# The second relational table kept as two float32r parts, and the fp32 product that makes it

### What does this kernel compute?

```python
N, E, D, R = 6250, 100000, 256, 8        # nodes, edges sorted by dst, width, relations
xn = layernorm(x)
h = xn
for l in range(2):                       # relational graph layers
    W = einsum('rb,bio->rio', coeffs[l], bases[l])          # 30 bases
    table = einsum('ni,rio->rno', h, W)                     # all nodes, all relations
    agg = segment_sum(table[edge_type, src] / deg[dst], dst)
    new = agg + h @ self_loops[l]
    h = relu(new) if l == 0 else new
x = x + h + linear_attention(xn)         # 8 heads, elu + 1 features
x = x + expert_ffn(layernorm(x))         # router argmax over 32 experts
```

### Which lines change?

The second table's rows become 512 wide: a float32r-rounded high part and the remainder. A gather of that table moves 2 KB a row instead of 1 KB, the ring for it holds 8 groups instead of 16, the one-hot is float32r, and one float32r product of 512 columns replaces one fp32 product of 256; VectorE then adds the two halves. In the first layer the rows and weights are no longer split: one fp32 product makes the table chunk, ScalarE copies it rounded, VectorE subtracts to get the low part, and four stores a block write it.

```diff
-RG = 16
+RG = (16, 8)
...
-        self.table = [dram(f"table{l}", (NP * R, D), F32) for l in range(2)]
+        self.table = [dram(f"table{l}", (NP * R, (1 + l) * D), F32) for l in range(2)]
...
-        self.width = D + 1 if l == 0 else D
-        self.ring = s.sb("ring", [P, RG, TPG, ROW])
+        self.rg = RG[l]
+        self.row = D if l == 0 else 2 * D
+        self.width = D + 1 if l == 0 else 2 * D
+        self.ring = s.sb("ring", [P, self.rg, TPG, ROW if l == 0 else 2 * D])
...
-        self.oh = s.sb("oh", [P, HALF, TPG // HALF, P])
+        self.oh = s.sb("oh", [P, HALF, TPG // HALF, P], F32 if l == 0 else F32R)
+        self.tiles = self.ring if l == 0 else self.ring[:, :, :, :].bitcast(F32R)
...
-                eng.indirect_dma_start(self.ring[:, q % RG, t, 0:D], None, self.g.table[self.l][:, :],
+                eng.indirect_dma_start(self.ring[:, q % rg, t, 0:self.row], None, self.g.table[self.l][:, :],
...
-                                          self.ring[:, ds(q & (RG - 1), 1), t, 0:self.width].rearrange("p o n -> p (o n)"),
+                                          self.tiles[:, ds(q & (self.rg - 1), 1), t, 0:self.width].rearrange("p o n -> p (o n)"),
...
+            def rows_low(lo, hi):
+                for n in range(lo, hi):
+                    reach(eng, hi_ok)
+                    V.tensor_tensor(rows[:, n, :, 1, :].bitcast(F32R), pm[:, n, 0:CW].rearrange("p (r d) -> p r d", d=D),
+                                    rows[:, n, :, 0, :], ALU.subtract).then_inc(lo_ok, 1)
+
             def step(b, k, prev):
                 agg.onehots(eng, b, seq)
+                if b > 1:
+                    rows_low(EARLY, NC)
                 if prev:
-                    low_part(1 - k)
                     keys(1 - k)
                 finish(b)
                 front(k)
-                if b == NB - 1:
-                    low_part(k)
+                if prev:
+                    rows_low(0, EARLY if b < NB - 1 else NC)
...
-                x, w = (high[:, k, :, :], low[:, k, :, :]), (whigh, wlow)
                 for n in range(NC):
                     for h in range(H2):
-                        for i, j in ((0, 0), (0, 1), (1, 0)):
-                            mm = nc.tensor.matmul(pm[:, n, 0:CW], x[i][:, h, :], w[j][:, h, n * CW:(n + 1) * CW],
-                                                  start=(h == i + j == 0), stop=(h == H2 - 1 and i == 1))
+                        mm = nc.tensor.matmul(pm[:, n, 0:CW], x1T[:, k, h, :], wr[:, h, n * CW:(n + 1) * CW],
+                                              start=(h == 0), stop=(h == H2 - 1))
                     mm.then_inc(chunk_ok, 1)
...
+            def store(b):
                 for n in range(NC):
+                    reach(eng, stored[n], 16)
                     reach(eng, chunk_ok)
...
+                    nc.scalar.copy(rows[:, n, :, 0, :].bitcast(F32R),
+                                   pm[:, n, 0:CW].rearrange("p (r d) -> p r d", d=D)).then_inc(hi_ok, 1)
+
+            def send(b, lo, hi):
+                for n in range(lo, hi):
+                    reach(eng, lo_ok)
+                    eng.dma_start(table_rows(g, 1, b)[:, n * 2 * CW:(n + 1) * 2 * CW],
+                                  rows[:, n, :, :, :].rearrange("p r i d -> p (r i d)")).then_inc(stored[n], 16)
...
-                    ins = V.tensor_tensor(xb[:, j, :], xb[:, j, :], bo[:, :], ALU.add)
+                    V.scalar_tensor_tensor(out=xb[:, j, :], in0=agg.pagg[:, j, 0:D], scalar=g.dinv[:, ds(n - 1, 1)],
+                                           in1=xb[:, j, :], op0=ALU.mult, op1=ALU.add)
+                    ins = V.scalar_tensor_tensor(out=xl[:, :], in0=agg.pagg[:, j, D:2 * D], scalar=g.dinv[:, ds(n - 1, 1)],
+                                                 in1=bo[:, :], op0=ALU.mult, op1=ALU.add)
...
```

More of the change, by code:

```diff
@@ L29 @@
 NTP = NG * TPG
-RG = 16
+RG = (16, 8)
+REUSED = NG - min(RG)
 FREE = 1
@@ L86, in __init__ @@
         self.bound = s.sb("bound", [1, P], I32)
-        self.reuse = s.sb("reuse", [1, NG - RG], I32)
+        self.reuse = s.sb("reuse", [1, REUSED], I32)
         self.iota = s.sb("iota", [P, P])
@@ L161, in startup @@
         bni = s.sb("bni", [P, NB + 1], I32)
-        uio = s.sb("uio", [1, NG - RG], I32)
-        ush = s.sb("ush", [1, NG - RG], I32)
+        uio = s.sb("uio", [1, REUSED], I32)
+        ush = s.sb("ush", [1, REUSED], I32)
         idi = s.sb("idi", [P, P], I32)
@@ L261, in _ @@
             eng.iota(b128i[:, :], [[1, 1]], base=0, channel_multiplier=P).then_inc(io, 1)
-            eng.iota(uio[:, :], [[1, NG - RG]], base=2, channel_multiplier=0).then_inc(io, 1)
+            eng.iota(uio[:, :], [[1, REUSED]], base=2, channel_multiplier=0).then_inc(io, 1)
             eng.iota(g.nodei[:, :], [[P, NB]], base=0, channel_multiplier=1).then_inc(io, 1)
@@ L321, in edges @@
                 V.tensor_copy(bi[:, :], bf[:, :]).then_inc(bi_ok, 1)
-                seq(V.tensor_scalar(ush[:, :], dl[0:1, TPG - 1:(NG - RG) * TPG:TPG], 7, None, ALU.logical_shift_right))
+                seq(V.tensor_scalar(ush[:, :], dl[0:1, TPG - 1:REUSED * TPG:TPG], 7, None, ALU.logical_shift_right))
                 seq(V.tensor_tensor(g.reuse[:, :], ush[:, :], uio[:, :], ALU.add))
@@ L489, in __init__ @@
         self.groups_in, self.gate, self.ring_ok = sems["groups_in"], sems["gate"], sems["ring_ok"]
-        self.landed = [s.sem(f"landed{j}") for j in range(RG)]
+        self.landed = [s.sem(f"landed{j}") for j in range(self.rg)]
         self.agg_ok, self.agg_free = sems["agg_ok"], sems["agg_free"]
@@ L500, in count @@
     def count(self, eng, between=None):
+        rg = self.rg
         for q in range(NG):
-            eng.wait_ge(self.landed[q % RG], 16 * sum(min(TPG, NT - p * TPG) for p in range(q % RG, q + 1, RG)))
+            eng.wait_ge(self.landed[q % rg], 16 * sum(min(TPG, NT - p * TPG) for p in range(q % rg, q + 1, rg)))
             eng.sem_inc(self.groups_in, 1)
@@ L508, in gather @@
     def gather(self, eng):
+        rg = self.rg
         for q in range(NG):
-            if q >= RG and q % FREE == 0:
-                last = eng.value_load(self.g.reuse[0:1, q + FREE - 1 - RG:q + FREE - RG], min_val=2, max_val=NG + NB)
+            if q >= rg and q % FREE == 0:
+                last = eng.value_load(self.g.reuse[0:1, q + FREE - 1 - rg:q + FREE - rg], min_val=2, max_val=NG + NB)
                 eng.wait_ge(self.pairs, last)
@@ L515, in gather @@
                 at = q * TPG + t
-                eng.indirect_dma_start(self.ring[:, q % RG, t, 0:D], None, self.g.table[self.l][:, :],
+                eng.indirect_dma_start(self.ring[:, q % rg, t, 0:self.row], None, self.g.table[self.l][:, :],
                                        bass.IndirectOffsetOnAxis(ap=self.g.idx[:, at:at + 1], axis=0)
-                                       ).then_inc(self.landed[q % RG], 16)
+                                       ).then_inc(self.landed[q % rg], 16)
     def begin(self, eng):
@@ L525, in begin @@
         if self.l == 0:
-            for j in range(RG):
+            for j in range(self.rg):
                 ins = self.nc.vector.memset(self.ring[:, j, :, D:ROW], 1.0)
@@ L572, in gnn_first @@
     NC = 4
+    EARLY = 2
     CW = R * D // NC
@@ L576, in gnn_first @@
         agg = Aggregate(nc, s, g, 0)
[L577 to L581, removed]
+        rows = s.sb("rows", [P, NC, R // NC, 2, D])
         ws = s.sb("ws", [P, H2, D])
@@ L602, in gnn_first @@
         kv_in, zrow_ok, zeroed = (s.sem(n) for n in ("kv_in", "zrow_ok", "zeroed"))
-        xn_ok, xT_ps, high_ok, low_ok, split_ok = (s.sem(n) for n in ("xn_ok", "xT_ps", "high_ok", "low_ok", "split_ok"))
-        chunk_ok, half_ok, rows_ok = (s.sem(n) for n in ("chunk_ok", "half_ok", "rows_ok"))
+        xn_ok, xT_ps = (s.sem(n) for n in ("xn_ok", "xT_ps"))
+        chunk_ok, hi_ok, lo_ok = (s.sem(n) for n in ("chunk_ok", "hi_ok", "lo_ok"))
         p_ok, p_free, kt_ok, er_ok, kf_ok, kv_done = (s.sem(n) for n in (
@@ L608, in gnn_first @@
         kept = [s.sem(f"kept{k}") for k in range(2)]
-        stored = [s.sem(f"stored{k}") for k in range(2)]
+        stored = [s.sem(f"stored{n}") for n in range(NC)]
         dve_own = g.dve_own
@@ L646, in seq @@
                 reach(eng, dve_own)
[L648 to L651, removed]
             def keys(k):
@@ L696, in _ @@
                 step(b, b % 2, b > 0)
[L697 to L701, removed]
             keys((NB - 1) % 2)
+            rows_low(0, NC)
             agg.end(eng)
@@ L737, in multiply @@
                 k = b % 2
-                reach(eng, low_ok)
+                eng.wait_ge(x1T_ok, b + 1)
                 if b:
-                    eng.wait_ge(rows_ok, b)
-                x, w = (high[:, k, :, :], low[:, k, :, :]), (whigh, wlow)
+                    eng.wait_ge(lo_ok, NC * b)
                 for n in range(NC):
                     for h in range(H2):
-                        for i, j in ((0, 0), (0, 1), (1, 0)):
```

(44 more changed lines are left out.)

### What did one profiled run look like?

The page is one execution under the profiler, slowest core; times in us unless marked ns, Lnnn a source line. Parts: engine busy times, 40 slices in busy tenths (PEclk is TensorE's granted clock), DMA queues, the critical chain, the costliest instruction groups (busy, mean ns, idle before and its releaser), DMA issues. The chain is left out here.

```text
span 3374.6 us, 38468 instructions
## 1 busy us (share of the span) xinstructions
PE 2389.6 (71%) x9532; PEld 1726.7 (51%) x9532; DVE 1068.4 (32%) x3122; ACT 625.6 (19%) x1391; POOL 1645.5 (49%) x1712
## 2 busy tenths in 40 slices
PE   6999357777777777777882666666666666676297
PEld 3788235555555555555561454444444445455165
DVE  2787022222222222222230233333333333334133
ACT  4455101111111111110120011111111121110033
POOL 0000555555555555555506555555555555551545
PEclk8999668888888888888895777777777777788577
DMA  8764433333333343343423333323333232331531
GB/s 227 241 241 189 144 99 128 127 129 127 128 125 125 125 135 114 126 137 118 134 79 103 89 89 91 90 88 87 91 90 92 88 88 85 90 88 31 176 101 55
DMA packets 159892, 397.28 MB, mean 118 GB/s; under 512 B 34926, under 2 KB 92241, under 8 KB 145932
## 3 DMA queue, kind: packets, MB, share of 16 engines
q0 software_dynamic: 81648, 219.65, 22.2%
q10 hardware_dynamic: 35772, 124.12, 9.5%
q1 hardware_dynamic: 42337, 51.93, 5.4%
HBM read 260.70 MB, written 138.94 MB: 118 GB/s over the span
## 5 line engine op out<-in xcount | busy, mean ns | idle before, releaser
L516 POOL DMA_INDIRECT gnn_ring<-table,g_idx x1564 | 1509.8, 965 | 1385.6 <-PE gnn_pagg L559 659.3
L559 PE MATMUL gnn_pagg<-gnn_ring,gnn_oh 128*128 x3904 | 1205.8, 457 | 460.3 <-issue 410.1
L559 PEld LDWEIGHTS gnn_pagg<-gnn_ring,gnn_oh 128*128 128x128 f32 x3904 | 830.5, 226 | 873.0 <-issue 750.0
L543 DVE TENSOR_TENSOR gnn_oh<-gnn_col,g_dst 128x256 f32<-128x256 f32 x976 | 409.5, 426 | 1440.5 <-DVEq L50 1190.9
L801 ACT COPY second_wr<-gnn_pm 128x512 f32<-128x512 f32 x196 | 102.2, 598 | 1092.4 <-DMA pre_bs<-in_L_gnn_bases 1025.7
L1081 ACT ACTIVATE gnn_qe<-gnn_pq,gnn_bq 128x128 f32<-128x128 f32 x98 | 36.1, 368 | 1064.9 <-remote 1020.1
L403 PE MATMUL pre_psum<-pre_whigh,pre_high 128*128 128x512 f32 x392 | 159.0, 406 | 13.9 <-DVE pre_low L310 9.0
L718 PE MATMUL gnn_po<-gnn_ws,g_xT 128*128 128x256 f32 x196 | 79.2, 463 | 114.4 <-issue 113.0
L337 DVE SCALAR_TENSOR_TENSOR second_wr<-pre_bs,pre_cr,second_wr 128x512 f32<-128x512 f32 x232 | 159.4, 746 | 2.8
L745 PE MATMUL gnn_pm<-gnn_whigh,gnn_high 128*128 128x512 f32 x392 | 157.3, 401 | 2.8 <-issue 2.0
L745 PE MATMUL gnn_pm<-gnn_whigh,gnn_low 128*128 128x512 f32 x392 | 153.3, 391 | 5.0 <-issue 5.0
(11 more groups left out here) (177 smaller groups left out, 2398.9 us busy)
## 6 DMA issues: line engine op xcount, KB each, us to landing
table<-pre_rows ACTq DMA_DIRECT2D x49, 1024.0 KB
table<-second_wr ACTq DMA_DIRECT2D x48, 1024.0 KB
gnn_ring<-table,g_idx POOLq DMA_INDIRECT x1564
bucket<-gnn_zrow SPq DMA_DIRECT2D x16, 650.0 KB
g_xT<-bucket SPq DMA_DIRECT2D x20, 520.0 KB, 6.4
pre_bs<-in_L_gnn_bases SPq DMA_DIRECT2D x32, 240.0 KB
pre_bs<-in_L_gnn_bases SPq DMA_DIRECT2D x30, 256.0 KB
x1T<-gnn_x1T ACTq DMA_DIRECT2D x49, 128.0 KB
```

Of the source, the lines that this page charges most:

```text
L516: eng.indirect_dma_start(self.ring[:, q % RG, t, 0:D], None, self.g.table[self.l][:, :], bass.IndirectOffsetOnAxis(ap=self.g.idx[:, at:at ...
L543: self.nc.vector.tensor_tensor(self.oh[:, h, :, :], self.col[:, :].unsqueeze(1).to_broadcast([P, n, P]), self.g.dst[:, ds(q * TPG + h * n, ...
L559: mm = nc.tensor.matmul(pagg[:, k, 0:self.width], self.oh[:, h, i, :], self.ring[:, ds(q & (RG - 1), 1), t, 0:self.width].rearrange("p o n ...
```

### How fast was the old version?

| what | value |
|---|---|
| measured time, median of 3 | 3387.76 us (3386.52 to 3390.41) |
| profiled execution | 3376.49 us, its span 3374.6 us |
| PE / PEld / DVE / ACT / POOL busy | 71% / 51% / 32% / 19% / 49% |
| first layer, 1000 to 1700 us | 26 blocks; PE busy 314.61 us of the 400 us from 900 to 1300, clock 0.87, 128 GB/s |
| second layer, 2000 to 2900 us | 33 blocks; PE busy 326.37 us of the 500 us from 2400 to 2900, clock 0.77, 88 GB/s |
| startup, 0 to 300 us | 231 GB/s at a DMA share of 0.69 |
| one gather of a tile on POOL (L516) | mean 965 ns, and 0.3 us of issue before it |
| one-hot of two tiles on DVE (L543) | mean 426 ns |

### What did the forecast say?

The prediction took TensorE to hold most of the path in both layers, with VectorE's one-hots limiting the second layer's gain. It summed 3388 - 195 (second layer) + 30 (first layer) = about 3223 and predicted 3225 us, range 3120 to 3310.

### Did it help?

Slower: a run takes 3.4% more time than it did.

The kernel with the change takes 3501.24 us (median of 8), beside 3387.14 us for the kernel before: a ratio of 1.0341, 95% interval 1.0326 to 1.0356. It is slower. In the profiled executions the span grew from 3374.6 to 3502.9 us, 128.3 us.

What follows compares the result with a forecast made beforehand.

Steps and rivals of the forecast that it cites:

- below the 23 us that is left: Second layer: GpSimd needs 20 us a block to issue gathers, below the 23 us left of the block.
- VectorE gets four subtractions; both have room: First layer: VectorE takes four subtractions and the table store doubles; both were said to have room.
- The product, +1.7 us a block and 0.6 us after what is given back: First layer's table product: 5.5 to 7.2 us, 1.7 us more; part given back at later gaps, leaving 0.6 us a block, 30 us.
- The second layer, 4 us a block saved, 195 us: Second layer's one-hot products: about 3.3 us a block saved, perhaps 1 us more from a shorter loop body; 195 us over 49 blocks.
- The one-hot's pace: Second layer: VectorE's one-hot pairs start 0.86 us apart, so ten need about 9 us, not 5, for a block's products.
- The way to the other side: Doubled gathers and eight-group ring starve TensorE: second layer stays 27 us a block, first pays 1.7 us; about 3465 us; slower 0.10.

### Why was the prediction wrong?

The main cause: in the first layer the change lets VectorE wait for the table chunks of one block before it makes the one-hots of the next, and that wait lies in a chain that nothing hides. With the two subtractions, and their stores, moved behind the one-hots and nothing else changed, the kernel took 3419.6 us where the whole change took 3528.9 us, each on a chip on which the kernel before took 3449 us: the change without that order is 1% faster, with it 2.2% slower (3.4% on the chip first used).

The sum missed in both layers. The second layer was to save 195 us and saved 62; the first was to cost 30 us and cost 193, and that turned the gain into a loss.

- **How a block is paced.** The prediction priced the engines' busy time in a block and took GpSimd's gathers as a bound beside it (20 us, "below the 23 us that is left"). They are not beside it but ahead of it. A block is a run of 16 gathers of 1.25 us and then GpSimd's wait for TensorE: 20.0 + 7.7 us in the first layer before, 20.0 + 11.9 us after. The waits of the kernel before held the sign of it: GpSimd waited 229.2 us for TensorE in 900 us of the second layer, 6.8 us a block, which with the 20.0 us makes up the whole block, while TensorE's rows had gaps that nothing explained. The prediction read this wait as slack. Two engines that each wait for the other take turns, and the time is their sum. (It had also read the blocks as 26.9 and 27.3 us, from counts in a window; from start to start they were 27.7 and 26.6 us.)
- **Why they take turns.** While gathers run back to back, what TensorE signals after its sums reaches the other engines late: in the second layer 9.4 us (before) and 12.2 us (after) behind the modelled end of the product, and in both layers of both kernels 2.7 to 3.0 us behind the end of the last gather, by medians. With half of the gathers left out the delay fell to 2.1 us and the block to 15.0 us; with half of the bytes left out it stayed at 12.5 us. The Trainium skill, "Perfetto Trace Analysis", section "Per-instruction lifecycle", says that TensorE's end in a profile is computed from the instruction's size and a delay, and that the semaphore update comes later and is not in the shown window. The trace agrees that the shown end can be far from the signal: by 6.6 us for the last of four chunks in one block, due at 1315.7 us and seen at 1322.3 us. What delays them is open, and so is whether only the signals come late or TensorE's work too: in the kernel before its next sums started only 0.3 us ahead of the last chunk signal, though the one-hots had mostly been ready for 5 us.
- **"VectorE gets four subtractions; both have room": the step that failed in the first layer.** VectorE has room in its busy time (34% of the span), but not at that place. Two of its subtractions wait for ScalarE's copies, which wait for the late signals, and the next one-hots stand behind them. The next block's first sums had started 0.3 us before the last of these signals and came to start 3.8 us after it. The time of a block rose by 4.2 us, 193 us over the layer, where 30 us had been put down. All four subtractions ahead of the one-hots cost a further 96 us.
- **The product, +1.7 us a block and 0.6 us after what is given back.** The size of the product was read well: 16 passes from start to start take 6.9 us (7.2 had been said). But it costs next to nothing: with the product alone changed, and the splits dropped, the kernel took 1.001 of its time before (0.9991 to 1.003). In one block of the kernel after its rows end at 1315.5 us, while the gathers run on to 1319.4 us. The one trace with the product alone changed has 28.9 us a block in the first layer, on a chip that was slower in the second layer too, so that a few tenths of a microsecond a block may be its own.
- **The second layer, 4 us a block saved, 195 us: the step that failed there.** It saved 1.15 us a block by blocks 5 to 45, 62 us over the layer. The shorter products could only shorten GpSimd's wait, from 6.8 to 5.6 us a block, since the 16 gathers stay. The one-hot's pace, which the prediction took as the bound, is not one at that pitch: TensorE and VectorE did all 20 products in blocks of 15.0 us once half of the gathers were left out. The products did not take 9 us either, but about 11.1 us by the pace of four tiles, with the granted clock at 0.50, and the 12.26 us that the prediction started from had 4 us at 0.50 in them. Over 2400 to 2900 us the granted clock fell from 0.77 to 0.71, with TensorE busy for 257 of the 500 us instead of 326.
- **The way to the other side.** The prediction named doubled gathers and a smaller ring that starve TensorE, with 3465 us. The sign came out so, but not by this: with rows of 1 KB again the second layer took 1218.6 us, with rows of 2 KB 1217.9 us, and it had become shorter and not longer. It is the first layer that lost.
- **What stays open.** With the subtractions behind the one-hots GpSimd's wait in the first layer was still 9.9 us a block, against 7.7 us in the kernel before on the first chip and 8.9 us with the product alone changed on the same chip; of the 4.2 us a block, 2.6 are shown to come from the order. In 28 of 41 blocks the first one-hots still came after the last chunk signal; in the one such block that was read, VectorE's additions for keys and values held them, which wait for another late signal of TensorE. Neither the ring of 8 groups nor the doubled store was tried by itself. The loss also differs by chip, 3.4% and 2.2%.

### What carries over to other kernels?

Where one engine's run and its wait for another add up to the time of a block (here 20.0 + 11.9 us, a block of 32 us), price a change by what it adds between the one's last signal and the other's next start, not by busy time: a table product 1.4 us longer, less the splits that went with it, cost at most 0.3% under the run, and two subtractions in the chain cost 109 us. When an instruction that waits for a late producer is put ahead of one that a critical engine needs, it hands its wait on; move it behind. Date a producer by when its consumer starts, not by where its own row ends.

### What did the hardware show unexpectedly?

- TensorE's signals after a block's sums came 12.2 us after their modelled end under runs of 16 gathers and 2.1 us after it under runs of 8, and it was not the bytes gathered (12.5 us with rows of 1 KB). By medians they arrived 1.7 to 3.2 us after the last gather ahead of them had ended, in both layers and in every run. Signals of quite different products came in one bunch: in one block of the first layer those of the projection (due at 953.2 us), of the four table chunks and of the transposes (due at 964.4 us) all came between 965.18 and 965.49 us.
- A gather of 128 rows takes GpSimd 0.95 us and 0.30 us of issue whether a row has 1 KB or 2 KB.
- The same kernel before took 3387 us on one chip and 3449 us on each of two others, and the whole change lost 3.4% on the first and 2.2% on one of the others.
